# A recommendation tower on one core: 13 instead of 10 features looked up by matmul, and a wait of GpSimd at the head of each group of gathers

## The chip, the cores and the metric

The kernel runs on one core of one Trainium2 chip. The metric is the device time of one execution in microseconds (us), the median of several runs. Five engines work side by side: PE (TensorE), DVE (VectorE), ACT (ScalarE), POOL (GpSimd) and SP (SyncE, which here only issues transfers). Each runs its own list of instructions in order and meets the others through semaphores.

## The reference

```python
e = jnp.stack([tbl_0[ids[:, 0]], ..., tbl_26[ids[:, 26]]], axis=1)   # (512, 27, 128)
interactions = jnp.einsum('bnd,bmd->bnm', e, e)
i, j = jnp.triu_indices(27, k=1)
z = interactions[:, i, j]                                            # (512, 351)
h = jnp.concatenate([z, dense_ctx], axis=1)                          # (512, 367)
h = jnp.maximum(h @ W_top1 + b_top1, 0.0)                            # 512 wide
h = jnp.maximum(h @ W_top2 + b_top2, 0.0)                            # 256 wide
y = h @ W_top3                                                       # (512, 1)
```

There are 27 tables with rows of 128 fp32: one of 125,000 rows, eight of 12,500, twelve of 1,250 and six of 1,000. The batch is 512.

## The kernel before

The batch is cut into T = 4 tiles of 128. The 27 features reach the tile `ET` (transposed rows of all features, the embedding dimension on the partitions) by two ways.

**Gathered.** `PICKED = 10` leaves FG = 17 gathered features. They are cut into `QUADS`, groups of up to four: 4, 4, 4, 4, 1 a batch tile, so NQ = 5 and 20 groups in all, numbered n = t * NQ + q. GpSimd walks through them in that order (L269 to L279): for each feature one indirect DMA of 128 rows (64 KB) into the ring `rows` of RING = 8 groups, counted by the semaphore `gathered[t][q]`. From the ninth group on it waits until PE has emptied the ring's place (`filled`). PE's `transposes(n)` waits for the group's gathers, transposes each tile of rows into `psT`, and ACT or DVE copies that to `ET` (`quad_copy`).

**Looked up by matmul.** The 10 smallest tables, of 8 or 10 chunks of 128 rows (`CH`), are loaded whole by SP, three at a time, each with its row of 512 indices broadcast to all partitions (256 KB). ACT and DVE split a table into a high and a low part (`split_high`, `split_low`) and make one-hot matrices of the indices (`make_hot` on DVE, `make_last_hot` on ACT). `pick(k)` on PE multiplies both parts of all chunks with the one-hots, 2 x 8 or 2 x 10 matmuls of 128x512 fp32r, and ACT copies the sum to `ET` (`pick_copy`). Parts and one-hots have two buffers. SP issues the indices of table k as soon as the one-hots of k - 3 are made, and table k as soon as its low part is. w1, the dense columns, w2 and the biases follow on SP's queue behind the last table.

PE's list begins with `pick(0)`, `pick(1)`, `transposes(0)`, `pick(2)`, `transposes(1)` and so on: `transposes(x - LAG)` behind `pick(x)`, with LAG = 1. So `DURING_PICKS` = FP - LAG quads are transposed between the picks. Behind the picks all three compute engines follow one list, `steps` (L201 to L207), written by hand:

- `("unit", m)`: pair products, four units a batch tile, each of 16 matmuls; DVE and ACT copy the results to `gram`. When the four are through, SP writes `gram` to memory and reads it back regrouped as `zT` (L245 to L247, L238).
- `("quad", n)`: the transposes of one group of gathers and the copy to `ET`. units(t) needs all quads of tile t.
- `mlp(t)`: `layer1`, `layer2`, `layer2_end`; `layer3` gives y. `layer1(t)` waits for `y_ready` of the tile before.
- For the last tile, layer 1 is taken chunk by chunk as `zT` arrives (`last_layer1`).

Before, quads are mixed between the units (`interleaved`), mlp(0) and units(2) come before the last four quads.

Of the kernel before, what the change touches and what calls it, by code (L numbers as in the profile page):

```python
# [5 lines left out]
def dlrm_tower(nc, dense_rows, ids, picked_ids, gathered_tables, picked_tables,  # L6
# [22 lines left out]
    T = B // P  # L29
# [3 lines left out]
    QUADS = [list(range(f, min(f + 4, FG))) for f in range(0, FG, 4)]  # L33
    NQ = len(QUADS)
# [21 lines left out]
    DURING_PICKS = FP - LAG  # L56

    ctx = ExitStack()
    with ctx:
# [6 lines left out]
        def sem(name):  # L66
            return ctx.enter_context(nc.semaphore(name))
# [52 lines left out]
        gathered = [[sem(f"gathered_{t}_{q}") for q in range(NQ)] for t in range(T)]  # L120
# [65 lines left out]
        def units(t):  # L186
            return [("unit", U * t + u) for u in range(U)]

        def quads(a, b):
            return [("quad", n) for n in range(a, b)]  # L190

        def interleaved(many, few):
            out = []
            for x, step in enumerate(many):
                out.append(step)
                out += few[len(few) * x // len(many):len(few) * (x + 1) // len(many)]
            return out

        def mlp(t):
            return [("layer1", t), ("layer2", t), ("layer2_end", t)]  # L200

        steps = interleaved(units(0), quads(DURING_PICKS, 2 * NQ)) + quads(2 * NQ, 2 * NQ + 2)
        steps += interleaved(units(1), quads(2 * NQ + 2, 3 * NQ))
        steps += mlp(0) + quads(3 * NQ, 3 * NQ + 1) + units(2) + [("layer3", 0)]
        steps += quads(3 * NQ + 1, 3 * NQ + 2) + mlp(1) + quads(3 * NQ + 2, 4 * NQ) + [("layer3", 1)] + units(3)
        steps += mlp(2) + [("chunk", 0), ("chunk", 1), ("layer3", T - 2), ("chunk", 2), ("chunk", 3),
                           ("relu1", T - 1), ("layer2", T - 1), ("layer3", T - 1)]  # L207

# [51 lines left out]
        @block.gpsimd  # L260
        def _(pool):
            pool.memset(ident[:, :], 0.0).then_inc(ident_zero, 1)
            pool.wait_ge(ident_zero, 1)
            pool.affine_select(out=ident[:, :], in_=ident[:, :], compare_op=ALU.not_equal, fill=1.0, base=0,
                               pattern=[[-1, P]], channel_multiplier=1).then_inc(ident_ready, 1)

            for x, chunks in enumerate((min(CH), max(CH))):
                pool.iota(row_int[:, x, :], pattern=[[1, CM]], base=0, channel_multiplier=chunks
                          ).then_inc(row_int_ready, 1)  # L269
            pool.wait_ge(ids_in, 16)  # L270
            for n in range(T * NQ):
                t, q = divmod(n, NQ)
                if n >= RING:
                    pool.wait_ge(filled, n - RING + 1)
                for x, f in enumerate(QUADS[q]):
                    pool.indirect_dma_start(  # L276
                        out=rows[:, n % RING, x, :], out_offset=None, in_=gathered_tables[f],
                        in_offset=bass.IndirectOffsetOnAxis(ap=ids_sb[:, t, f:f + 1], axis=0),
                    ).then_inc(gathered[t][q], 16)  # L279
# [311 lines left out]
    return [c + [-1] * (128 - len(c)) for c in chunks]  # L591


PICKED = 10
TAIL = 4


# [45 lines left out]
```

## Time and profile before

| | |
|---|---|
| median of 3 runs | 133.12 us (132.83 to 136.65) |
| profiled execution | 133.12 us |
| its span | 131.3 us |
| busy: PE, POOL, DVE, ACT | 111.9, 78.9, 70.6, 67.1 us |

The span runs from the first to the last instruction; 1.8 us of the execution lie around it. Busy time of PE is modelled and matmuls overlap, so a busy PE is not one at its peak. "psT", "psG" and "psH" are PE's outputs for transposes, for picks and pair products, and for the layers. A chain is followed backwards from the last instruction, at each step to what released it; "issue" is time in which the engine waited for nothing the profile shows.

### The profile page before, as it was taken

How to read it: one execution, taken by the hardware profiler on the slowest of the kernel's cores; microseconds unless marked ns; L12 is line 12 of the kernel's file. 1: busy time of each engine (PE TensorE's matmuls, PEld its weight loads, DVE VectorE, ACT ScalarE, POOL GpSimd, SP SyncE). 2: the span in 40 equal slices, each digit the busy share in tenths (PEclk: the TensorE clock that was granted, in tenths of full speed). 3: DMA queues.
4: the chain of work that ended last, by engine and by line, in shares of the span. 5: the costliest groups of instructions: out<-in, count | busy, mean ns of one | idle time of the engine just before them, and what ended most of it. 6: DMA issues, size and time to landing. Idle time of an engine off the chain costs nothing.

```text
span 131.3 us, 1993 instructions
## 1 busy us (share of the span) xinstructions
PE 111.9 (85%) x728; PEld 97.8 (75%) x728; DVE 70.6 (54%) x145; ACT 67.1 (51%) x109; POOL 78.9 (60%) x76
## 2 busy tenths in 40 slices
PE   5889695967059999999799686699998999999993
PEld 5757473845047888888599685699996997999891
DVE  4499999596804499991036556041167313671131
ACT  4089976979119479974436554131166022671021
POOL 2288898779778788888787777877877500000000
PEclk9999999999955999999999999869999999999999
DMA  3997677846751499311121382217512640006200
GB/s 57 334 349 272 207 192 246 276 113 259 180 208 41 111 347 358 99 54 36 55 60 40 119 178 70 60 49 206 108 44 61 190 72 5 0 0 164 44 0 1
DMA packets 15779, 17.28 MB, mean 132 GB/s; under 512 B 9881, under 2 KB 11993, under 8 KB 15642
## 3 DMA queue, kind: packets, MB, share of 16 engines
q1 hardware_dynamic: 13450, 12.44, 30.4%
q0 software_dynamic: 2176, 4.46, 11.9%
q10 hardware_dynamic: 144, 0.26, 1.0%
q8 instruction: 6, 0.10, 0.3%
q14 instruction: 3, 0.02, 0.1%
HBM read 15.45 MB, written 1.71 MB: 131 GB/s over the span
## 4 chain that ended last, share of the span: by engine, by line
POOL 46%; PE 33%; issue 12%; DMA 5%; DVE 1%; ACT 1%; DVEq 0%
POOL rows L276 46%; PE psG L326 13%; PE psH L340 9%; PE psH L370 6%; DMA ids_sb<-in_ids 3%; PE psG L352 3%; DMA rows<-in_tbl,ids_sb 2%; PE psT L289 2%; PE psH L383 1%; ACT ET L485 0%; DVE y_sb L459 0%; DVE gram L437 0%; DVE gram L438 0%; ACT h L540 0%; DVEq L436 0%
## 5 line engine op out<-in xcount | busy, mean ns | idle before, releaser
L276 POOL DMA_INDIRECT rows<-in_tbl,ids_sb x68 | 78.1, 1148 | 24.4 <-issue 20.4
L309 PE MATMUL psG<-hot,parts 128*128 128x512 f32 x176 | 45.3, 413 | 1.1 <-ACT parts L498 1.1
L309 PEld LDWEIGHTS psG<-hot,parts 128*128 128x128 f32 x176 | 33.9, 198 | 9.3 <-ACT parts L498 1.3
L422 DVE TENSOR_SCALAR hot<-pick_ids,row_no 128x512 fp32r<-128x512 int32 x76 | 31.4, 482 | 5.7 <-PE psG L309 3.0
L326 PE MATMUL psG<-ET 128*122 128x104 f32 x256 | 29.6, 277 | 0.8 <-ACT ET L489 0.8
L326 PEld LDWEIGHTS psG<-ET 128*122 128x122 f32 x256 | 28.9, 194 | 1.2 <-issue 1.2
L289 PE MATMUL psT<-ident,rows 128*128 128x128 f32 x68 | 11.4, 290 | 13.4 <-DMA rows<-in_tbl,ids_sb 12.1
L437 DVE COPY gram<-psG 26x208 f32<-26x208 f32 (+1 forms) x17 | 8.3, 486 | 25.3 <-PE psG L326 25.2
L289 PEld LDWEIGHTS psT<-ident,rows 128*128 128x128 f32 x68 | 8.1, 147 | 16.7 <-DMA rows<-in_tbl,ids_sb 15.3
L427 DVE TENSOR_TENSOR parts<-table,parts 128x1024 fp32r<-128x1024 f32 (+1 forms) x10 | 13.2, 1322 | 7.5 <-ACT parts L501 7.5
L529 ACT COPY gram<-psG 26x208 f32<-26x208 f32 (+1 forms) x17 | 8.3, 489 | 16.2 <-PE psG L326 16.2
L485 ACT COPY ET<-psT 128x512 f32<-128x512 f32 (+1 forms) x15 | 8.5, 565 | 15.2 <-PE psT L289 15.1
L489 ACT COPY ET<-psG 128x512 f32<-128x512 f32 x10 | 10.8, 1082 | 7.6 <-PE psG L309 7.2
L340 PE MATMUL psH<-zT,w_sb 121*128 121x128 f32 (+1 forms) x96 | 11.7, 281 | 0.5 <-DVE y_sb L459 0.5
L340 PEld LDWEIGHTS psH<-zT,w_sb 121*128 121x128 f32 (+1 forms) x96 | 11.4, 198 | 0.7 <-issue 0.7
L501 ACT CAST parts<-table 128x1024 fp32r<-128x1024 f32 (+1 forms) x9 | 10.4, 1154 | 0.5 <-DMA table<-in_tbl 0.5
L370 PE MATMUL psH<-h,w_sb 128*128 128x128 f32 x64 | 8.8, 283 | 0.0
L508 ACT ACTIVATE hot<-pick_ids,row_no 128x512 fp32r<-128x512 int32 x12 | 8.5, 728 | 0.0
L438 DVE COPY gram<-psG 26x208 f32<-26x208 f32 (+1 forms) x17 | 8.4, 491 | 0.2
L530 ACT COPY gram<-psG 26x208 f32<-26x208 f32 (+1 forms) x17 | 8.4, 491 | 0.2
L370 PEld LDWEIGHTS psH<-h,w_sb 128*128 128x128 f32 x64 | 7.8, 191 | 0.6 <-ACT h L536 0.6
L454 DVE TENSOR_SCALAR h<-psH,b_sb 128x128 f32<-128x128 f32 x7 | 2.2, 346 | 10.6 <-PE psH L370 10.6
(27 smaller groups left out, 45.7 us busy)
## 6 DMA issues: line engine op xcount, KB each, us to landing
table<-in_tbl SPq DMA_DIRECT2D x6, 512.0 KB, 5.2
table<-in_tbl SPq DMA_DIRECT2D x4, 640.0 KB, 6.3
pick_ids<-in_picked_ids SPq DMA_DIRECT2D x9, 256.0 KB, 5.0
pair_blocks<-gram SPq DMA_DIRECT2D x8, 176.0 KB, 2.1
rows<-in_tbl,ids_sb POOLq DMA_INDIRECT x68, 3.1
w_sb<-in_w SPq DMA_DIRECT2D x1, 1024.0 KB, 9.5
zT<-pair_blocks SPq DMA_DIRECT2D x12, 60.5 KB
w_sb<-in_w SPq DMA_DIRECT2D x1, 512.0 KB, 9.8
```

The source lines that it names most:

```text
L276: pool.indirect_dma_start(out=rows[:, n % RING, x, :], out_offset=None, in_=gathered_tables[f], in_offset=bass.IndirectOffsetOnAxis(ap=ids ...
L289: last = pe.transpose(psT[:, n % 2, x, :], rows[:, n % RING, x, :], ident[:, :])
L309: last = pe.matmul(psP[:, k % 2, :], parts[:, k % 2, x, c, :], hot[:, k % 2, c, :], start=x == 0 and c == 0, stop=x == 1 and c == CH[k] - 1)
L326: last = pe.matmul(o, stationary, group[:, :, 1:F], start=True, stop=True)
L340: last = pe.matmul(psH[:, n // 2, n % 2, :], w1_sb[0:ROWS[c], c, P * n:P * (n + 1)], zT[0:ROWS[c], t, c, :], start=c == 0, stop=c == NC - 1)
L370: last = pe.matmul(h2_psum(t, n), w2_sb[:, k, P * n:P * (n + 1)], h1[:, k, :], start=k == first, stop=k == end)
L422: dve.tensor_scalar(hot[:, k % 2, c, :], pick_ids[:, k % TABLES, :], row_number(k, c), None, ALU.is_equal).then_inc(hot_ready, 1)
L427: dve.tensor_tensor(parts[:, k % 2, 1, 0:CH[k], :], table[:, k % TABLES, 0:CH[k], :], parts[:, k % 2, 0, 0:CH[k], :], ALU.subtract).then_i ...
L485: act.copy(*quad_views(n)).then_inc(et_act, 1)
L489: act.copy(ET[:, :, :, :, FG + k], psP[:, k % 2, :].rearrange("d (t s g) -> d t g s", t=T, s=S)).then_inc(picked_out, 1)
L501: act.copy(parts[:, k % 2, 0, 0:CH[k], :], table[:, k % TABLES, 0:CH[k], :]).then_inc(high_ready, 1)
L508: act.activation(hot[:, k % 2, c, :], pick_ids[:, k % TABLES, :], ACT.Abs, bias=row_number(k, c), scale=-1.0).then_inc(distance_ready, 1)
```

## The change

```diff
-        def interleaved(many, few):
-            ...
-        steps = interleaved(units(0), quads(DURING_PICKS, 2 * NQ)) + quads(2 * NQ, 2 * NQ + 2)
-        steps += interleaved(units(1), quads(2 * NQ + 2, 3 * NQ))
-        steps += mlp(0) + quads(3 * NQ, 3 * NQ + 1) + units(2) + [("layer3", 0)]
-        steps += quads(3 * NQ + 1, 3 * NQ + 2) + mlp(1) + quads(3 * NQ + 2, 4 * NQ) + [("layer3", 1)] + units(3)
+        steps = units(0) + quads(DURING_PICKS, DURING_PICKS + 2) + units(1) + quads(DURING_PICKS + 2, T * NQ)
+        steps += mlp(0) + units(2) + [("layer3", 0)] + mlp(1) + units(3) + [("layer3", 1)]
...
                 if n >= RING:
                     pool.wait_ge(filled, n - RING + 1)
+                if n >= 1:
+                    before = (n - 1) % NQ
+                    pool.wait_ge(gathered[(n - 1) // NQ][before], 16 * len(QUADS[before]))
                 for x, f in enumerate(QUADS[q]):
...
-PICKED = 10
+PICKED = 13
```

With 13 picked features (six tables of 8 chunks, seven of 10) 14 are gathered: groups of 4, 4, 4 and 2 a tile, NQ = 4, 16 groups. DURING_PICKS is 12, so quads 0 to 11 are transposed between the picks, 12 and 13 behind units(0), 14 and 15 behind units(1). The last quads come ahead of mlp(0). GpSimd, ahead of the first gather of each group but the first, waits until all gathers of the preceding group have landed.

## Rows read from the trace of the kernel before

**Rows 1.** The page, busy us, share of the span and instructions of each engine

```profile
PE 111.9 (85%) x728; PEld 97.8 (75%) x728; DVE 70.6 (54%) x145; ACT 67.1 (51%) x109; POOL 78.9 (60%) x76
```

**Rows 2.** The chain that ended last, in order of time: start us, us, what

```profile
0.74 4.58 DMA ids_sb<-in_ids
5.32 0.28 issue
...
80.34 0.30 issue
80.65 2.46 DMA rows<-in_tbl,ids_sb
83.15 0.66 PE psT L289 x4
```

**Rows 3.** Gathers in four stretches: durations (ns), first and last start, landing (us)

```profile
L276 POOL DMA_INDIRECT rows<-in_tbl,ids_sb x5: 1107/1278/1971, 26.4 to 33.1; - x5
DMA to landing us min/median/max: 4.3/5.5/6.7
...
L276 POOL DMA_INDIRECT rows<-in_tbl,ids_sb x5: 944/945/1180, 34.7 to 39.9; - x5
DMA to landing us min/median/max: 2.4/3.2/3.7
...
L276 POOL DMA_INDIRECT rows<-in_tbl,ids_sb x11: 940/1280/2587, 41.2 to 58.6; - x11
DMA to landing us min/median/max: 2.7/4.6/7.0
...
L276 POOL DMA_INDIRECT rows<-in_tbl,ids_sb x35: 940/944/947, 60.7 to 103.1; - x35
DMA to landing us min/median/max: 2.4/2.5/3.4
```

**Rows 4.** The timeline: start us, us, engine line op out<-in [idle before <-releaser]

```profile
16.63 0.66 PE L289 MATMUL psT<-ident,rows 128*128 128x128 f32 x4 [1.29 <-DMA rows<-in_tbl,ids_sb]
...
37.60 1.11 PE L289 MATMUL psT<-ident,rows 128*128 128x128 f32 x4 [5.49 <-DMA rows<-in_tbl,ids_sb]
38.36 5.87 PE L309 MATMUL psG<-hot,parts 128*128 128x512 f32 x15
...
41.20 1.64 POOL L276 DMA_INDIRECT rows<-in_tbl,ids_sb  x1 [0.30 <-issue]
...
42.84 0.33 SPq L219 DMA_DIRECT2D pick_ids<-in_picked_ids  x1
```

**Rows 5.** The page's transfers (KB each, us to landing) and one pick of the timeline

```profile
table<-in_tbl SPq DMA_DIRECT2D x6, 512.0 KB, 5.2
table<-in_tbl SPq DMA_DIRECT2D x4, 640.0 KB, 6.3
...
w_sb<-in_w SPq DMA_DIRECT2D x1, 1024.0 KB, 9.5
...
54.36 4.82 PE L309 MATMUL psG<-hot,parts 128*128 128x512 f32 x20
```

**Rows 6.** The chain behind the last gathers it holds, in order of time

```profile
86.94 3.88 PE psH L340 x32
...
92.92 0.44 PE psT L289 x4
...
100.18 0.03 issue
...
101.78 3.81 PE psH L340 x32
...
107.69 0.45 PE psT L289 x4
...
109.71 7.03 PE psG L326 x64
```

**Rows 7.** Windows: stretch, busy us (count) by engine, PEclk, DMA share, GB/s

```profile
38.00:44.00 6.00, 6.00 (x19) 4.86 (x18) 1.49 (x1) 4.02 (x6) 4.78 (x5) 0.58 0.22 57
```

## What the change was expected to do

> **What bounds the kernel now.** I read the page first, for who is busy: TensorE (PE) 85% of the span, GpSimd (POOL) 60% [rows 1]. The larger share doesn't name the bound, so I went on to the chain that ended last. It begins with the landing of the gathers' indices, then walks down POOL's gathers one after another until 80.3 us, takes the landing of one of them, and only then turns to PE [rows 2]. Up to 80.3 us the kernel is as long as its row of gathers; behind that it is as long as PE's last stages. So whatever stretches the row of gathers stretches the span, until PE's own work is longer.
>
> The third view was the gathers themselves. There are 17 x 4 = 68, one every 1.25 us where nothing disturbs them (0.94 of work [rows 3], 0.30 of gap [rows 2]), and POOL waits for nothing between them. The time from a gather's start to its landing is longer than that spacing, so two or more are always in flight: that overlap is what the change removes at the head of each group. The landing has two prices: 2.5 us in the median from 60 us on, and 4.6 to 5.5 us, up to 7.0, while the lookup tables are loaded [rows 3]. The count is from the start of the instruction, which the chain confirms: the fourth gather of group 13 starts at 80.65, and PE's transposes of it begin at 83.15 [rows 2].
>
> **The change, part by part.** *Fewer gathers.* 14 gathered features for 4 batch tiles are 56 instead of 68. By the quiet spacing that takes 12 x 1.25 = 15 us out of POOL's row. There are now four groups a tile, of 4, 4, 4 and 2, so 16 groups: 12 of four, 4 of two.
>
> *The wait.* It stands at 15 group heads. Nothing but gathers is queued behind it on POOL; PE waits for those in `transposes`. With it a group's landing follows the one before by (spacings inside the group) + (landing of its last gather) + (POOL's resumption). Resumption: 0.28 us from the landing of the indices to the first gather [rows 2]. Every landing below is the last one of a group.
>
> Quiet group of four: 3 x 1.25 + 2.5 + 0.28 = 6.5 us, where four gathers took 5.0 before. Quiet group of two: 1.25 + 2.5 + 0.28 = 4.0.
>
> Groups beside table loads: the gathers take 1.28 us in the median there against 0.94 [rows 3]. I take a spacing of 1.4, between 1.25 and 1.58, because DVE, which works through most of that stretch, now has pauses. The landing needs a choice. After each landing ACT copies the quad, rounds the next table and makes the last one-hot chunks, and only then does SP issue the next index row and table: in the one place of before where PE had waited long, until a landing at 37.6, SP issued at 42.8, 5.2 us later [rows 4]. With 8 chunks a table, whose rounding and hot chunk are shorter, I put it at 4.3 us. The last gather of a group of four starts at 0.28 + 3 x 1.4 = 4.5 us after the landing: the burst starts just as this gather moves its data. The gathers from 41.20 on, where such a burst follows at 42.84 and w1 behind it, took 4.6 us in the median and 7.0 at most; the five beside the burst before that 4.3 to 6.7; without one it is 2.4 to 2.5 [rows 3, 4]. A burst itself needs 5.2 to 6.3 us [rows 5]. I take 5.0 for a group of four: 4.2 + 5.0 + 0.28 = 9.5 us. In a group of two the last gather starts 1.7 us after the landing, when the old burst is nearly out and the new one not issued: 1.4 + 3.1 + 0.28 = 4.8 us.
>
> Which groups are these: the last table (pick 12) is released by pick 9, so by the landing of group 6, and w1, 1 MB and 9.5 us to landing [rows 5], and w2 follow on the same queue and cover group 8. So groups 1, 2, 4, 5, 6, 8 at 9.5 and groups 3, 7 at 4.8; then 9, 10, 12, 13, 14 at 6.5 and 11, 15 at 4.0. Group 0 is as before: its four rows land at 16.6 [rows 4].
> 16.6 + 6 x 9.5 + 2 x 4.8 + 5 x 6.5 + 2 x 4.0 = 123.7 us is the landing of group 15, the last gather. In before the last one starts at 103.1.
>
> *Three more picks.* They are tables of 10 chunks, 20 matmuls and 4.82 us each [rows 5], 14.5 us in all on PE, with DVE's and ACT's share behind them as now. Thirteen picks end at 7.1 + 6 x 3.9 (16/20 of 4.82) + 7 x 4.8 + twelve quads of about 0.6 = 71 us if PE never waits (the first starts at 7.1, behind the loads). But `transposes(x - 1)` stands between the picks, so pick x + 1 can't start before group x - 1 has landed, and those landings are 9.5 us apart: pick 12 starts at group 10, near 97 us. The picks lie wholly beside the gathers and cost nothing. If that cover went (gathers free), they would cost their 14.5 us. SP's table loads are later too, by the same landings, and only PE's picks need them.
>
> *The order of the steps.* Before, two product stages, `mlp(0)` and `units(2)` ran while POOL was still gathering. Now all quads come ahead of `mlp(0)`. units(0) (7 us [rows 6]) fits ahead of group 13's landing and units(1) ahead of group 15's; neither costs anything. Everything from `mlp(0)` on starts after the last landing: nothing on PE covers it. Its length, from the chain of before: from 86.94, where mlp(0) starts, to the end at 131.3 is 44.4 us [rows 6]. Out of it fall the quads between the stages, 92.92 to 93.36 and 107.69 to 109.71 (the latter with a layer3), 2.5 us. layer3(1) now stands behind units(3) and ahead of mlp(2), whose layer1 waits for its y; the same sequence of before, from the end of units(2) at 100.18 to 101.78, took 1.6 us. Two transposes at the head: 0.3. Tail: 44.4 - 2.5 + 1.6 + 0.3 = 43.8 us. The round trip of the last pairs through memory is under mlp(2) as before. The 12 transposes fewer are hidden.
>
> Sum: span 123.7 + 43.8 = 167.5. The profiled run of before took 133.12 us with a span of 131.3, 1.8 us around it; this run is also the median of the three. 167.5 + 1.8 = 169.3; I say 169.5.
>
> **The bounds.** Below: all landings at the quiet price, 16.6 + 11 x 6.5 + 4 x 4.0 = 104.1, plus 45.6 is 149.7. Above: all gathers 1.64 + 0.30 us, as the one at 41.20, and landings of 6.7: groups of four 12.8, of two about 8.5, so 16.6 + 77 + 17 + 40.5 + 45.6 = 197.
>
> **Rivals.** *Quiet landings, 150 to 160.* PE's pauses thin the table traffic: one burst of 5 to 6 us per 8 us instead of per 5, and a gather that wins the race pays 2.5. For it: the gathers at 34.7 to 39.9, during such a pause, landed in 3.2 in the median [rows 3]. Against it: the burst is tied to the landing and falls on the fourth gather.
> The Trainium skill, DMA: Bandwidth & Descriptors, section Anatomy of one DMA, gives one price for a DMA from this queue, about 2.0 us plus bytes over 436 GB/s, an estimate of 2.15 us for 64 KB. By that rule the quiet rival, slightly below it, is the result; this case's quiet rows (2.4 to 2.5) are near it, those beside table loads (4.3 to 7.0) are not.
>
> *Heavier landings or a slow PE clock, 178 to 195.* After the 5.5 us wait at 37.6 PE had a granted clock of 0.58 in the next 6 us, and 15 matmuls took 5.9 us [rows 4, 7]. At that rate a pick of 20 matmuls is 20/15 x 5.87 = 7.8 us, 8.9 with its quad (1.11): still under 9.5, so hidden, but not under 6.5; in the tail a slow start costs 2 to 3 us. Where the clock comes with landings of 6 us, this is the result.
>
> *The wait costs nothing, not slower, 129 to 136.* If a group's last landing were there as soon as POOL reaches the next head, POOL would end at 5.6 + 56 x 1.25 + 1.3 = 77 us, PE would be the bound: picks to 71, units(0), units(1) and four quads 16, tail 45.6, in all 133. This needs the last landing by 87.3 us for no loss, 70.7 us behind group 0 for 15 groups; the quiet price already asks 87.5 us. Only a landing 1.1 us shorter in each of the 15, 1.4 us from start to landing, would do it, and no row is below 2.4.
>
> **Chances.** My forecast, 162 to 178: 0.60. Quiet, below 162: 0.22. Heavy, above 178: 0.15. Not slower: 0.03, of it 0.02 within 2% and 0.01 faster. About 2% is what a measurement of this kernel can tell from no change. All other cases are slower, 0.97. Leaving out the outer parts of the quiet and heavy cases gives 155 to 181.
>
> **What would show it.** In the profile after: POOL idle at 15 heads, released by the landing of rows, 2.2 us each at the quiet price and 3 to 5 beside tables; the chain of waits made of POOL and landings up to the last gather near 121 us; PE waiting before most quads in the picks, about 4 us each for groups of four; the last landing near 124 and 44 us behind it. If the last landing is near 104, the quiet price was right; if PE's wait for quads is small in the picks and its clock is near 0.5, PE paced them. The prediction is wrong outright if POOL shows no waits at its heads.

## The result, and the profile after

| | before | changed |
|---|---|---|
| median of 12 runs each | 135.50 us (131.90 to 137.83) | 176.59 us (173.72 to 181.82) |
| profiled execution | 133.12 us | 174.94 us |
| its span | 131.3 us | 173.4 us |

The ratio is 1.32 (95% interval 1.311 to 1.332): the change makes the kernel 32% slower. That ratio is taken over the executions within 1.5% of the fastest of each kernel; the medians of all twelve give 1.30. The forecast was 169.5 us, in a range of 155 to 181.

The page of the changed kernel: busy us, share of the span and instructions of each engine, the chain that ended last by engine and by line, and the gathers' group (busy, mean ns | idle before, releaser).

```profile
PE 130.2 (75%) x776; PEld 111.7 (64%) x776; DVE 83.1 (48%) x170; ACT 78.8 (45%) x124; POOL 69.1 (40%) x64
...
DMA 34%; POOL 29%; PE 22%; issue 12%; DVE 2%; POOLq 0%; ACT 0%; DVEq 0%
...
L270 POOL DMA_INDIRECT rows<-in_tbl,ids_sb x56 | 68.2, 1218 | 58.4 <-DMA rows<-in_tbl,ids_sb 37.2
```

PE has more work than before [rows 1] and yet a smaller share of a longer span. POOL has less, 69.1 us against 78.9. What has lengthened the span is neither: a third of the chain is now DMA, the landings of gathers, and POOL stands idle for 58.4 us ahead of its gathers. The waits say for whom (us in total, times, longest us):

```profile
POOL rows L270 <- DMA rows<-in_tbl,ids_sb: 37.2, 13, 5.3
PE psT L283 <- DMA rows<-in_tbl,ids_sb: 35.2, 10, 7.0
...
POOL rows L270 <- PE psT L283: 4.6, 2, 2.4
```

The 4.6 us put down to PE are two more heads of groups, at which the landing came last too: there are 15 heads, 41.8 us. PE in its turn waits 35 us for quads.

The chain that ended last, in order of time (start us, us, what), shows the cadence. First a group of four beside table loads, then a group of two, then a quiet group of four and the last one:

```profile
27.53 0.94 POOL rows L270
28.47 0.30 issue
28.77 0.95 POOL rows L270
29.72 0.30 issue
30.02 0.94 POOL rows L270
30.96 0.30 issue
31.27 5.69 DMA rows<-in_tbl,ids_sb
36.96 0.26 issue
37.22 0.94 POOL rows L270
38.16 0.30 issue
38.46 2.43 DMA rows<-in_tbl,ids_sb
40.90 0.26 issue
...
104.69 0.94 POOL rows L270
...
108.43 2.49 DMA rows<-in_tbl,ids_sb
110.93 0.02 issue
110.95 0.02 POOLq L268
110.97 0.72 issue
111.69 0.94 POOL rows L270
...
127.32 2.41 DMA rows<-in_tbl,ids_sb
129.73 0.04 issue
129.77 0.44 PE psT L283 x2
130.21 3.69 PE psH L334 x32
```

In the first lines three gathers pass at 1.25 us each, the fourth needs 5.69 us from its start to its landing, and only then does the next group begin. Before, the chain went from one gather to the next with nothing but the gap of 0.30 between them [rows 2]. The last landing is at 129.73, and 43.7 us of PE's work stand behind it.

### The profile page after: what moved, and what is told of

The parts are those of the page before. It is cut to its first block, busy times and chain, and to the rows that moved or that the text cites. A ratio compares the mean times of both kernels' runs of the same rounds, so it can differ in the third digit from the quotient of the medians.

```text
span 173.4 us, 2138 instructions
## 1 busy us (share of the span) xinstructions
PE 130.2 (75%) x776; PEld 111.7 (64%) x776; DVE 83.1 (48%) x170; ACT 78.8 (45%) x124; POOL 69.1 (40%) x64
## 4 chain that ended last, share of the span: by engine, by line
DMA 34%; POOL 29%; PE 22%; issue 12%; DVE 2%; POOLq 0%; ACT 0%; DVEq 0%
DMA rows<-in_tbl,ids_sb 31%; POOL rows L270 29%; PE psG L320 7%; PE psH L334 7%; PE psH L364 5%; DMA ids_sb<-in_ids 3%; PE psG L346 2%; PE psT L283 1%; DVE gram L432 1%; DVE gram L431 1%; PE psH L377 1%; DVE y_sb L453 0%; ACT h L534 0%; POOLq L59 0%; POOLq L268 0%
## 5 line engine op out<-in xcount | busy, mean ns | idle before, releaser
L270 POOL DMA_INDIRECT rows<-in_tbl,ids_sb x56 | 68.2, 1218 | 58.4 <-DMA rows<-in_tbl,ids_sb 37.2
L303 PE MATMUL psG<-hot,parts 128*128 128x512 f32 x236 | 63.7, 428 | 1.4 <-ACT parts L492 1.4
L303 PEld LDWEIGHTS psG<-hot,parts 128*128 128x128 f32 x236 | 48.1, 209 | 12.7 <-ACT parts L492 1.7
L416 DVE TENSOR_SCALAR hot<-pick_ids,row_no 128x512 fp32r<-128x512 int32 x101 | 41.3, 481 | 13.5 <-PE psG L303 10.3
L421 DVE TENSOR_TENSOR parts<-table,parts 128x1280 fp32r<-128x1280 f32 (+1 forms) x13 | 17.8, 1365 | 21.9 <-ACT parts L495 21.9
L479 ACT COPY ET<-psT 128x512 f32<-128x512 f32 (+1 forms) x14 | 7.7, 547 | 33.4 <-PE psT L283 33.4
L483 ACT COPY ET<-psG 128x512 f32<-128x512 f32 x13 | 14.0, 1074 | 15.6 <-PE psG L303 15.5
L495 ACT CAST parts<-table 128x1280 fp32r<-128x1280 f32 (+1 forms) x12 | 14.1, 1177 | 0.0
L502 ACT ACTIVATE hot<-pick_ids,row_no 128x512 fp32r<-128x512 int32 x17 | 11.9, 725 | 0.0
L506 ACT ACTIVATE hot<-hot 128x512 fp32r<-128x512 f32 x17 | 10.3, 628 | 0.3
```

The source lines that it names most:

```text
L270: pool.indirect_dma_start(out=rows[:, n % RING, x, :], out_offset=None, in_=gathered_tables[f], in_offset=bass.IndirectOffsetOnAxis(ap=ids ...
L303: last = pe.matmul(psP[:, k % 2, :], parts[:, k % 2, x, c, :], hot[:, k % 2, c, :], start=x == 0 and c == 0, stop=x == 1 and c == CH[k] - 1)
L416: dve.tensor_scalar(hot[:, k % 2, c, :], pick_ids[:, k % TABLES, :], row_number(k, c), None, ALU.is_equal).then_inc(hot_ready, 1)
L421: dve.tensor_tensor(parts[:, k % 2, 1, 0:CH[k], :], table[:, k % TABLES, 0:CH[k], :], parts[:, k % 2, 0, 0:CH[k], :], ALU.subtract).then_i ...
L483: act.copy(ET[:, :, :, :, FG + k], psP[:, k % 2, :].rearrange("d (t s g) -> d t g s", t=T, s=S)).then_inc(picked_out, 1)
L495: act.copy(parts[:, k % 2, 0, 0:CH[k], :], table[:, k % TABLES, 0:CH[k], :]).then_inc(high_ready, 1)
```

## Experiments

Each set of runs stood beside its own runs of the kernel before, whose medians are given. Executions of one kernel differ by up to 7% within a set, so small differences are read with the trace.

**1. The wait alone taken away.** From the changed kernel:

```diff
-                if n >= 1:
-                    before = (n - 1) % NQ
-                    pool.wait_ge(gathered[(n - 1) // NQ][before], 16 * len(QUADS[before]))
```

> The changed kernel without the wait at the group heads; 13 picks and the new order of steps stay. Theory (the wait carries nearly the whole loss): POOL's 56 gathers end before 95 us, PE is busy through the picks, which end near 76 to 80 us, and the rest of PE's work, about 60 us, follows: 134 to 139 us, within about 3% of the kernel before. Rival (three more picks and the order carry a good part of it): over 150 us.

Measured: 141.6 us (138.4 to 142.7), before 131.0: of 32% some 7 to 8 are left. By the medians, taken on different chips, 35 us of the change's 41 go with the wait. The median is 2.6 us above the expectation, whose range was too low for its own terms: picks to 76 or 80, 60 behind them and 1.5 outside the span are 137.5 to 141.5. It had also left out that between the picks PE still waits for landings, three times, 9.5 us in all (us in total, times, longest):

```profile
PE psT L280 <- DMA rows<-in_tbl,ids_sb: 9.5, 3, 4.3
```

Its chain leaves the gathers only at 65.2; the picks end at 80.5. The rest is PE's own work, 59.6 us.

**2. The wait alone added.** To the kernel before, with its 10 picks and its order, the same three lines are added.

> The kernel before (10 picks, 17 gathers a tile, its own order) with the wait added and nothing else. Theory: 19 heads instead of 15 pay a landing each, beside tables 4 to 5 us, later 2 to 2.5 us, so the last gather lands near 148 us where it landed at 105.9, and some 22 us of PE's work follow: 165 to 178 us, as slow as the changed kernel or so. Rival (the wait is dear only where 13 tables are loaded): under 155 us.

Measured: 175.8 us (175.5 to 177.1), before 131.0: ratio 1.346 (1.332 to 1.360). The wait alone, in the old kernel, costs 45 us, as much as the whole change. The last gather starts here at 147.2 (ns min/median/max, first and last start us), where it started at 103.1:

```profile
L279 POOL DMA_INDIRECT rows<-in_tbl,ids_sb x68: 938/944/2286, 5.6 to 147.2; - x68
...
POOL rows L279 <- DMA rows<-in_tbl,ids_sb: 47.0, 16, 5.3
POOL rows L279 <- PE psT L292: 7.2, 3, 2.6
```

19 heads, 54.2 us of idle time in place of 19 gaps of 0.30: 48.5 us. The instructions themselves are no longer than before: POOL is busy for 74.5 us against 78.9 [rows 1], which leaves the 44 us by which the last gather is later. With 15 heads the changed kernel pays less for the wait than this one, 41.8 us of idle time against 54.2; its three picks take out four heads and put in PE's work.

**3. Two groups in flight.** From the changed kernel:

```diff
-                if n >= 1:
-                    before = (n - 1) % NQ
-                    pool.wait_ge(gathered[(n - 1) // NQ][before], 16 * len(QUADS[before]))
+                if n >= 2:
+                    before = (n - 2) % NQ
+                    pool.wait_ge(gathered[(n - 2) // NQ][before], 16 * len(QUADS[before]))
```

> The changed kernel, but each head waits for the group before the last one, so that two groups are in flight. Theory (the price is the landing that nothing overlaps): a group's four gathers take at least 5 us, which covers a quiet landing of 2.5 and most of those beside tables; the last gather starts at 90 to 97 us instead of 127, and the time is 140 to 145, that of the kernel without the wait. Rival (the wait itself costs, whatever it waits for): 155 us or more.

Measured: 143.0 us (140.9 to 148.0), before 132.7: ratio 1.076 (1.060 to 1.093). Nearly the same number of waits (14 for 15) stands in POOL's list, and nearly all of the loss is gone:

```profile
L270 POOL DMA_INDIRECT rows<-in_tbl,ids_sb x56: 940/1191/2584, 5.5 to 91.8; - x56
its engine sat idle before it (us, times) until:
  issue: 15.5, 51
  DMA ids_sb<-in_ids: 3.9, 1
  DMA rows<-in_tbl,ids_sb: 1.2, 4
```

A wait that is met costs POOL nothing that these rows show beyond its usual gap (1.2 us for four, 0.3 each). The price is the landing that nothing overlaps.

**4. The order alone.** In the kernel before, `steps` is replaced by that of the changed kernel:

```diff
-        steps = interleaved(units(0), quads(DURING_PICKS, 2 * NQ)) + quads(2 * NQ, 2 * NQ + 2)
...
+        steps = units(0) + quads(DURING_PICKS, DURING_PICKS + 2) + units(1) + quads(DURING_PICKS + 2, T * NQ)
+        steps += mlp(0) + units(2) + [("layer3", 0)] + mlp(1) + units(3) + [("layer3", 1)]
```

> The kernel before with only the order of the steps changed: all quads ahead of mlp(0). By the prediction's working everything from mlp(0) on, 43.8 us, follows the last landing, which stays near 106 us: 150 to 152 us. Rival (the order is free, PE does the same work at other times): 133 to 138 us.

Measured: 154.3 us (152.8 to 156.6), before 131.0: ratio 1.176 (1.158 to 1.193). The mechanism is the expected one. The chain leaves the gathers at the last landing, 106.6:

```profile
104.12 2.48 DMA rows<-in_tbl,ids_sb
106.60 0.04 issue
106.65 0.47 PE psT L287
107.12 5.67 PE psH L338 x32
```

The time is 2.3 us above the expectation, most of it because the first layer takes 5.67 us instead of 3.88 [rows 6]. PE had mostly waited before it, and its granted clock was down (stretch, busy us and counts by engine, PEclk, DMA share, GB/s):

```profile
95.00:106.00 11.00, 2.80 (x11) 2.01 (x12) 0.69 (x1) 0.58 (x1) 7.62 (x9) 0.50 0.18 53
106.00:112.00 6.00, 5.89 (x31) 5.29 (x30) 1.30 (x3) 0.38 (x1) 0.00 (x0) 0.58 0.01 2
```

0.50 is the lower of the clock's two levels, 1.2 GHz.

**5. A mixed order in the changed kernel.** The wait and the 13 picks stay:

```diff
-        steps = units(0) + quads(DURING_PICKS, DURING_PICKS + 2) + units(1) + quads(DURING_PICKS + 2, T * NQ)
-        steps += mlp(0) + units(2) + [("layer3", 0)] + mlp(1) + units(3) + [("layer3", 1)]
+        steps = units(0) + quads(12, 13) + units(1) + mlp(0) + quads(13, 14) + units(2) + [("layer3", 0)]
+        steps += quads(14, 15) + mlp(1) + quads(15, 16) + [("layer3", 1)] + units(3)
```

> The changed kernel with its wait and 13 picks, but mlp(0) and units(2) ahead of the last two quads. Theory: by the trace of the changed kernel the picks end at 105 us and PE then waits only 4.7 and 1.9 us for quads 13 and 15 and runs one units stage slowly (8.5 against 7.0 us); these 7 to 9 us come back and no more, since about 60 us of PE's work stand behind the picks in any order: 165 to 168 us. Rival (the last landing with 43.8 us behind it is the bound, and the order moves 14 us of them ahead of it): 158 to 162 us.

Measured: 166.4 us (163.2 to 171.3), before 131.0. By the medians 10 us come back. The median lies in the range of the theory, but four executions spread over 8 us do not separate it from the rival by time: the fastest, 163.2, lies between the two ranges. The trace does. In the profiled execution (a span of 169.8 us, the slowest of the four) PE starts units(0) at 112.1, when the picks have ended, and waits for no quad after that: 57.7 us follow. In the changed kernel it is 67.5 us from the same point, 105.9. So the order is worth 9.8 us there, and what follows the picks is PE's own work, as the theory had it.

**6. The mixed order without the wait.** The same kernel with the three lines of the wait gone.

> The changed kernel without the wait and with mlp(0) and units(2) ahead of the last quads; against the run without the wait it tells the price of the new order where gathers run free, against the kernel before that of the three more picks. Theory: with 14 gathered features the last gather lands at 95 us in either order, before PE wants it, so the order is worth under 1.5 us: 139 to 141; the remaining 8 to 10 us over the kernel before are the picks, which have become PE's critical work. Rival (the order costs here too): under 136.

Measured: 142.1 us (141.7 to 146.3), a little above the theory's range, before 132.7: ratio 1.078 (1.069 to 1.086); experiment 1, with the other order, had 141.6. So where gathers run free this order gains nothing, although it is worth 10 us with the wait and 23 in the kernel before. And three picks more in place of 12 gathers make a kernel without the wait 7 to 8% slower: the rival of 136 us falls.

**7. A ring of 14 groups.** `RING = 8` becomes `RING = 14` in the changed kernel.

> The changed kernel with a ring of 14 groups instead of 8, and nothing else. In its trace POOL resumes 0.26 us after a landing at the heads of groups 1 to 7 and 0.74 us at groups 8 to 15, where the wait for a place in the ring stands ahead of the new one. Theory: two waits in a row cost 0.46 us more although the first has long been met; a ring of 14 takes it from six heads (8 to 13), which then show 0.26 us, 2.8 us in all, 1.6% of the time. Rival (the longer resumption comes from something late in the kernel): all heads from 8 on stay at 0.74 us and the time is the same.

Measured: 176.4 us (175.8 to 176.9), before 132.7. The theory holds at the heads and fails in the time. Head of group 13, without a ring wait, against that of group 14, with one (start us, us, ..., idle before and releaser):

```profile
109.73 0.95 POOL L270 DMA_INDIRECT rows<-in_tbl,ids_sb  x1 [1.82 <-DMA rows<-in_tbl,ids_sb]
...
116.84 0.95 POOL L270 DMA_INDIRECT rows<-in_tbl,ids_sb  x1 [2.41 <-PE psT L283]
```

The quiet heads of groups 10 to 13 have 1.8 to 1.9 us of idle time (2.2 to 2.4 in the changed kernel), those of 14 and 15 2.3 to 2.4. From landing to gather the one kind takes 0.26 us, the other 0.76. The last landing is at 127.9 instead of 129.7; six shorter heads alone would give 3.0, and other gathers and landings differ between the two executions as well. But the 1.8 us don't reach the end. The chain behind it:

```profile
125.08 2.85 DMA rows<-in_tbl,ids_sb
127.98 0.69 PE psT L283 x2
128.67 6.12 PE psH L334 x32
```

The first layer takes 6.12 us instead of 3.69. Before it PE waited 4.0 us, in the changed kernel 1.5:

```profile
127.98 0.69 PE L283 MATMUL psT<-ident,rows 128*128 128x128 f32 x2 [3.96 <-DMA rows<-in_tbl,ids_sb]
```

Its granted clock was 0.68 in the 6 us of that layer, in the changed kernel 1.00 (ring of 14, then changed kernel; columns as in experiment 4):

```profile
130.00:136.00 6.00, 5.99 (x36) 5.80 (x36) 0.61 (x2) 0.63 (x2) 0.00 (x0) 0.68 0.07 9
...
130.00:136.00 6.00, 5.99 (x52) 5.74 (x51) 0.61 (x2) 1.01 (x3) 0.00 (x0) 1.00 0.45 102
```

There units(1) had been slow instead (8.52 us), after a wait of 5.0, and so had ended late. What was gained on one engine was given back by the clock of another.

**8. Thin table loads.** From the fourth pick on, the changed kernel loads 80 KB instead of 768 or 896 a pick:

```diff
+                    few = B if k < TABLES else 32
-                    sp.dma_start(pick_ids[:, k % TABLES, :], picked_ids[k].partition_broadcast(V)
+                    sp.dma_start(pick_ids[:, k % TABLES, 0:few], picked_ids[k][0:few].partition_broadcast(V)
...
+                some = CH[k] if k < TABLES else 1
-                sp.dma_start(table[:, k % TABLES, 0:CH[k], :],
+                sp.dma_start(table[:, k % TABLES, 0:some, :],
...
```

GpSimd also clears two chunks of each table buffer at the start.

> The changed kernel with its waits, but from the fourth pick on SP loads only 32 of the 512 indices and one chunk of each table (80 KB instead of 768 or 896 KB); the other chunks hold old data, so the picked sums are not the reference's; all engines' work stays. Theory (landings beside tables are long because of these loads): the landings of groups 1 to 7 fall from 2.4 to 5.7 us to 2.5 to 3, group 8 (beside w1) less; 12 us at most come back, 161 to 167 us. Rival (they are long because DVE's work holds the gathers' descriptors up): landings and time stay, 173 to 177.

Measured: 167.9 us (167.4 to 168.5), before 132.7: ratio 1.275 (1.265 to 1.284). 8.7 us come back against the changed kernel's median, some 6 by the two ratios (1.275 and 1.322). The time is 0.9 us above the theory's range and far from the rival's. Gathers of the thin kernel up to 72.3 us, first, then of the changed one up to 73.5:

```profile
L275 POOL DMA_INDIRECT rows<-in_tbl,ids_sb x28: 943/1267/4026, 13.7 to 72.3; - x28
DMA to landing us min/median/max: 2.4/2.9/6.6
```

```profile
L270 POOL DMA_INDIRECT rows<-in_tbl,ids_sb x26: 940/1198/3602, 16.7 to 73.5; - x26
DMA to landing us min/median/max: 2.4/4.0/6.7
```

The landings fall, the instructions do not: 1.2 to 1.3 us in the median, up to 4.0, with or without table loads. So table traffic lengthens the landings and something else the instructions.

**9. Narrow one-hots.** In the changed kernel, with its full table loads:

```diff
+                    few = B if k in (0, 1, 6, 7) else 8
-                    dve.tensor_scalar(hot[:, k % 2, c, :], pick_ids[:, k % TABLES, :], row_number(k, c), None, ALU.is_equal
+                    dve.tensor_scalar(hot[:, k % 2, c, 0:few], pick_ids[:, k % TABLES, 0:few], row_number(k, c), None,
...
```

> The changed kernel, but DVE writes only 8 of the 512 columns of its one-hot chunks in picks 2 to 5 and 8 to 12; the rest holds old data, so the picked sums are not the reference's. Tables, waits and all other engines' work stay. In the run with thin table loads the gathers between 13.7 and 72.3 us still took 1.27 us in the median against 0.95 later. Theory (DVE's one-hot instructions hold up the gathers' instructions): in picks 2 to 5 and 8 to 12 the gathers fall to about 0.95 us, the longest ones go, and 3 to 7 us come back: 169 to 173 us. Rival (something else in that stretch makes them long): gathers stay near 1.2 to 1.3 us in the median, time 175 to 177.

Measured: 170.9 us (170.2 to 175.8), before 136.0: ratio 1.301 (1.286 to 1.316). That is some 5.7 us below the changed kernel's median, but 2.7 by the ratios, whose intervals overlap. Gathers between 20 and 75 us of this kernel:

```profile
L270 POOL DMA_INDIRECT rows<-in_tbl,ids_sb x24: 940/946/1593, 19.8 to 74.8; - x24
```

and of the changed kernel:

```profile
L270 POOL DMA_INDIRECT rows<-in_tbl,ids_sb x25: 940/1187/3602, 18.7 to 73.5; - x25
```

So DVE's wide one-hots are the larger part of what makes gathers long. The Trainium skill, SBUF — State Buffer, section SBUF: two separate sides, says that DVE in some of its modes shuts GpSimd out of a shared port, so that it can't write descriptors. Its example is another operation than this comparison of int32; the runs here show the effect for this one, 0.95 against 1.19 us in the median and 1.6 against 3.6 at most. One kind of long gather is left: 2.03 us at 86.5, as in the changed kernel at 87.0, both beside DVE's `split_low`.

That shorter instructions make the kernel faster is not shown by the trace. The profiled execution was the slowest, 175.8 us. In it the gathers are busy for 59.3 us instead of 68.2, but POOL's idle time at the heads is 51.9 us instead of 41.8, and the last landing is at 130.5 instead of 129.7.

**10. Eleven picks.** A try at a faster kernel: no wait, `PICKED = 11`, so 16 gathered features in four full groups, quads mixed between the stages.

```diff
-PICKED = 13
+PICKED = 11
...
+        steps = units(0) + quads(10, 11) + units(1) + quads(11, 12) + mlp(0) + quads(12, 13) + units(2)
+        steps += [("layer3", 0)] + quads(13, 14) + mlp(1) + quads(14, 16) + [("layer3", 1)] + units(3)
```

> A try at a faster version: no wait, 11 features picked and 16 gathered (four full groups a tile, 64 gathers instead of 68), quads mixed between the stages. Theory: the kernel before is bound by both, by POOL up to 80 us and by PE behind it; four gathers fewer end POOL's row 5 us sooner, one pick more is 4.8 us of PE's work, so it lands within 2% of the kernel before, 130 to 135 us. Rival (POOL alone bounds the kernel before): 127 to 129 us.

Measured: 138.5 us (136.8 to 140.4), beside it before 136.0 (130.9 to 139.7). Not faster, and neither range is met; the lowest runs, 136.8 against 130.9, rather speak for slower. The chain leaves the gathers at 58.2 us, not at 83 as in the kernel before [rows 2], and from there on it is PE's: the row of gathers that was shortened is no longer the bound. PE still waits 11.3 us for landings:

```profile
PE psT L280 <- DMA rows<-in_tbl,ids_sb: 11.3, 4, 6.6
```

No version tried beats the kernel before. Not tried: to issue the table loads at other times.

## Why the prediction was right

The mechanism is shown from both sides: the wait taken out of the changed kernel gives 35 us back, the wait put into the old one costs 45, and a wait one group further back costs almost nothing. The size was 5.6 us too small for the profiled execution and 7.1 for the median of twelve.

*The chain and its sum.* By the chain of the changed kernel:

| term | forecast, us | measured, us |
|---|---|---|
| landing of group 0 | 16.6 | 16.5 |
| groups 1 to 8 | 66.6 | 67.3 |
| groups 9 to 15 | 40.5 | 46.0 |
| last landing | 123.7 | 129.7 |
| tail | 43.8 | 43.7 |
| outside the span | 1.8 | 1.5 |
| profiled execution | 169.3 | 174.9 |

*Groups beside tables.* Their sum was right to 0.7 us, each of them less so. I had 9.5 for each group of four; measured were 10.8, 9.7, 7.9, 10.6, 6.8 and, for group 8 beside w1, 12.9. The groups of two took 3.9 and 4.6 against 4.8. A single price over such a spread is an average that came out well, in part by luck. The tie that I argued from, SP's burst falling on the fourth gather, is seen at group 2: the gather starts at 31.27, SP issues at 32.09, the landing takes 5.69. At groups 4 and 5 SP had issued 3.9 and 2.5 us earlier (landings of 3.2 and 4.2 us), and at group 6 it came 1.3 us later and the gather landed in 2.8, as the quiet rival had it. That table traffic makes landings long was the working's assumption and is shown by experiment 8, with 6 to 9 us of the whole. That DVE's one-hots make the gathers' instructions long is shown by experiment 9; what that is worth in time, 3 to 6 us by ratio or median, is not clear of the noise.

*Quiet groups.* This is the term that was mis-sized, by 5.5 us, nearly the whole of the miss in the profiled execution. I took a resumption of 0.28 us at every head, from the one row where POOL had waited on a single semaphore [rows 2]. It is 0.26 at groups 1 to 7, but 0.76 from group 8 on, where the wait for a place in the ring stands ahead of the new one: 7 x 0.48 = 3.4 us. Experiment 7 shows it to be the second wait, not the late stage. The other 2.1 us are gathers up to 2.0 us long at groups 9 and 10, where picks still ran and I had called the stretch quiet, and a landing of 2.9 at group 13.

*The picks* lay beside the gathers, as said: pick 12 started at 99.9. Their price without that cover was named as 14.5 us; experiments 1 and 6 put the trade of gathers for picks at 9 to 11 us by the medians. Why it is less than 14.5 was not tested; the row of gathers is shorter by 12 in it, and PE waited for gathers in the kernel before too.

*The tail* of 43.8 us was right to 0.1 us. The statement that nothing covers it was right, and experiments 4 and 5 show its price: 23 us in the kernel before, 10 in the changed one. The step that is missing is another: I gave the order no price of its own. It depends on when the gathers end, and vanishes when they run free.

*The bounds.* The upper one takes 8.5 us for a group of two where its own terms (1.94 + 6.7 + 0.28) give 8.9; that moves it by less than 1 us.

*The rivals.* Quiet landings fall as a whole: even the thin kernel stays at 167.9. DVE goes on lengthening gathers in it, and 0.5 us more stands at half the heads. A slow clock is there, 0.91 in the mean, and I had kept it for the heavy case, since picks of 8 us fit under 9.5. That held: the landings set the pace. Not slower falls with every run that keeps the wait for the group just issued. The rule cited with the quiet rival, from the Trainium skill, DMA: Bandwidth & Descriptors, section Anatomy of one DMA, is one price for each DMA of this queue, by its figures an estimate of 2.15 us for a gather of 64 KB. The trace is near it in quiet stretches alone (2.4 to 2.5 us); beside table loads single landings take up to 5.8 in the chain.

## What to carry to other kernels

An engine that issues transfers and waits for the last landing before the next group pays start-to-landing minus its own spacing at each head: here 1.25 us plus a resumption where it is quiet, 1.2 to 4.6 us plus a resumption beside other traffic. A wait for the group before the last one bounds what is in flight as well, at no such price. And an order of stages, or a trade of gathers for matmuls, has no price of its own: read first where the last landing falls, then which engine has work that doesn't need it.

## What was not expected of the hardware

- Two semaphore waits in a row ahead of a gather cost 0.50 us more than one (0.76 against 0.26 us from the landing to the gather), although the first had long been met. Where both were met on arrival, as in experiment 3, the gap stayed at 0.3.
- A gather's instruction took up to 3.6 us on GpSimd, instead of 0.94, beside DVE's wide comparisons; with most of those comparisons 8 columns wide the longest in that stretch was 1.6.
- After a wait of PE of 4.0 us, with a granted clock of 0.68, the first layer took 6.1 us instead of 3.7, so that 1.8 us gained in the gathers were lost.
